# Ends, tables and registers at the hand-over from the batches to the routed tiles

## The diff under test

The ranks of the last batch are multiplied before its first routed block instead of after it, and VectorE reads them, and writes the ends of the classes, before it reads the attention's sums. SyncE sends the block behind all classes first, loads the ends in two multi-register loads instead of twelve single ones, and issues the end blocks behind them. The list of tiles is written before the low parts of `qn`. Tables are fetched one round ahead, after the rows of the first round; TensorE's first two rounds of registers are loaded inside the last batch's output stage. The first pieces of rows are shared out in another order between SyncE and ScalarE, and VectorE transposes the third tile before it adds the last batch's output.

```diff
--- before.py
+++ after.py
@@ -426,16 +426,13 @@
             rounds(sp, load, B)
 
             sp.wait_ge(zero_set, 3)
+            sp.dma_start(h_d[SENT:ROWS, :], tails).then_inc(zero_st, 16)
             sp.wait_ge(ends_rdy, 1)
-            for n in range(NCLS + 1):
-                if n < NCLS:
-                    g, k = divmod(n, NCLS // 2)
-                    j, i = PAIRS[k]
-                    end = sp.value_load(ends[0:1, 16 * g + 4 * j + i:16 * g + 4 * j + i + 1], min_val=0, max_val=SENT)
-                    tail = bass.ds(end, P)
-                else:
-                    tail = slice(SENT, ROWS)
-                sp.dma_start(h_d[tail, :], tails).then_inc(zero_st, 16)
+            for g in range(2):
+                end = nc.values_load_multi_w_load_instructions(ends[:, 16 * g + 1:16 * g + 12], [mybir.EngineType.SP], min_val=0, max_val=SENT,
+                                                               skip_runtime_bounds_check_because="a class ends inside its own rows")[1]
+                for j, i in PAIRS:
+                    sp.dma_start(h_d[bass.ds(end[4 * j + i - 1], P), :], tails).then_inc(zero_st, 16)
 
             sp.wait_ge(wexp_split, B)
             sp.wait_ge(infoi_rdy, 1)
@@ -443,24 +440,40 @@
             sp.wait_ge(hs_st, 16 * TB * B)
             sp.wait_ge(xT_rdy, 2 * (B - 1))
 
-            def tiles_in(q):
-
-                wait_apart(sp, tab_ld, 16 * TB * q)
-                rows_at = rows_of(mybir.EngineType.SP, q * TB, TB)
+            def table_in(q, t, at):
+                sp.dma_start(tab[:, bass.ds(q * TB + t, 1), :].rearrange("p t w -> p (t w)"),
+                             h_d[bass.ds(at, P), H1:HR].bitcast(i32)).then_inc(tab_ld, 16)
+
+            def tiles_in(q, ahead):
+
+                rows_at = rows_of(mybir.EngineType.SP, q * TB, 2 * TB if ahead else TB)
+                if ahead:
+                    wait_apart(sp, tab_ld, 16 * TB * (q + 1))
                 for t in range(TB):
-                    at = rows_at[t]
-                    if first_row(q) and t == 2:
-                        sp.wait_ge(qlo_rdy, DC * B)
                     wait_apart(sp, tr_done, TB * q + t - 3)
-                    pieces(sp, at, t, 0)
-                    sp.dma_start(tab[:, bass.ds(q * TB + t, 1), :].rearrange("p t w -> p (t w)"),
-                                 h_d[bass.ds(at, P), H1:HR].bitcast(i32)).then_inc(tab_ld, 16)
-
-            tiles_in(0)
+                    pieces(sp, rows_at[t], t, 0)
+                    if ahead:
+                        table_in(q + 1, t, rows_at[TB + t])
+
+            def first_tiles():
+                rows_at = rows_of(mybir.EngineType.SP, 0, 2 * TB)
+                pieces(sp, rows_at[0], 0, 0)
+                pieces(sp, rows_at[0], 0, 2)
+                sp.wait_ge(qlo_rdy, DC * B)
+                for t in (2, 3):
+                    pieces(sp, rows_at[t], t, 0)
+                for t in range(TB):
+                    table_in(0, t, rows_at[t])
+                sp.wait_ge(tab_ld, 16 * TB)
+                for t in range(TB):
+                    table_in(1, t, rows_at[TB + t])
+
+            first_tiles()
             sp.wait_ge(base_rdy, DC * B)
             sp.dma_start(out_rows(B - 1), res[:, :, :]).then_inc(base_st, 16)
-            with sp.Fori(1, NH) as q:
-                tiles_in(q)
+            with sp.Fori(1, NH - 1) as q:
+                tiles_in(q, True)
+            tiles_in(NH - 1, False)
 
         @block.tensor
         def _(pe):
@@ -499,6 +512,13 @@
                         mm = mm3(pe, bank[banks[half]][:, :], xnT_hi[:, c, t * P:(t + 1) * P], xnT_lo[:, c, t * P:(t + 1) * P],
                                  w1_hi[:, c, half * H1:(half + 1) * H1], w1_lo[:, c, half * H1:(half + 1) * H1], c == 0, c == DC - 1)
                 mm.then_inc(rh_done, 1)
+
+            expert_regs = [nc.alloc_registers(f"expert{n}", [mybir.EngineType.PE]) for n in range(2 * GT)]
+
+            def experts_in(q, half):
+
+                nc.regs_load(expert_regs[2 * TB * half:2 * TB * (half + 1)],
+                             experts_i[:, bass.ds(q * TB, TB), :].rearrange("p t n -> p (t n)"))
 
             def batch(b, last):
 
@@ -554,19 +574,26 @@
 
                 if first_row(b):
                     pe.wait_ge(w1_split, 2)
+                def ranks():
+
+                    pe.wait_ge(oh_rdy, b + 1)
+                    W = NSLOT
+                    pe.matmul(bank[5][:, 256:256 + TB * W], triones[:, 0, :], oh[:, :, :].rearrange("p t c -> p (t c)"),
+                              start=True, stop=False, skip_group_check=True)
+                    for n in range(TB, 0, -1):
+
+                        o = 256 + (TB + 1 - n) * W
+                        mm = pe.matmul(bank[5][:, o:o + n * W], triones[:, 1, :], oh[:, 0:n, :].rearrange("p t c -> p (t c)"),
+                                       start=False, stop=(n == 1), skip_group_check=True)
+                    mm.then_inc(rt_done, 1)
+
                 pe.wait_ge(eq_rdy, DC * (b + 1))
+                if last:
+                    ranks()
                 routed(0, (3, 4))
 
-                pe.wait_ge(oh_rdy, b + 1)
-                W = NSLOT
-                pe.matmul(bank[5][:, 256:256 + TB * W], triones[:, 0, :], oh[:, :, :].rearrange("p t c -> p (t c)"),
-                          start=True, stop=False, skip_group_check=True)
-                for n in range(TB, 0, -1):
-
-                    o = 256 + (TB + 1 - n) * W
-                    mm = pe.matmul(bank[5][:, o:o + n * W], triones[:, 1, :], oh[:, 0:n, :].rearrange("p t c -> p (t c)"),
-                                   start=False, stop=(n == 1), skip_group_check=True)
-                mm.then_inc(rt_done, 1)
+                if not last:
+                    ranks()
 
                 pe.wait_ge(phiq_rdy, DC * (b + 1))
                 pe.wait_ge(kstep, KS * b + 2)
@@ -631,6 +658,10 @@
                 pe.wait_ge(qlo_rdy, DC * (b + 1))
                 pe.wait_ge(hlo_rdy, HC * (b + 1))
                 for t in range(TB):
+                    if last and t == 2:
+                        pe.wait_ge(infoi_rdy, 1)
+                        experts_in(0, 0)
+                        experts_in(1, 1)
                     for c in range(DC):
                         mm3(pe, y(t), qn_hi[:, c, t * P:(t + 1) * P], qn_lo[:, c, t * P:(t + 1) * P],
                             m_hi[:, c, :], m_lo[:, c, :], False, False, True)
@@ -649,13 +680,6 @@
             pe.wait_ge(infoi_rdy, 1)
             pe.wait_ge(rsil_rdy, TB * B)
             pe.wait_ge(rg_rdy, TB * B)
-
-            expert_regs = [nc.alloc_registers(f"expert{n}", [mybir.EngineType.PE]) for n in range(2 * GT)]
-
-            def experts_in(q, half):
-
-                nc.regs_load(expert_regs[2 * TB * half:2 * TB * (half + 1)],
-                             experts_i[:, bass.ds(q * TB, TB), :].rearrange("p t n -> p (t n)"))
 
             def group(g, last):
                 tiles = LAST_TILES if last else GT
@@ -674,13 +698,12 @@
                             mm = mm3(pe, bank[t + n if apart else t][:, n * D:(n + 1) * D], rh_hi[t][:, j, :], rh_lo[t][:, j, :],
                                      wexp_hi[:, bass.ds(off, D)], wexp_lo[:, bass.ds(off, D)],
                                      (n == 0 or apart) and j == 0, j == HC - 1, True)
-                        if n == 0 and t % TB == 0 and not last:
+                        if n == 0 and t % TB == 0 and not last and not (first_row(g) and t == 0):
                             experts_in(2 * g + t // TB + 1, 1 - t // TB)
                         if n == 0 and apart:
                             mm.then_inc(half_done, 1)
                     mm.then_inc(sw_done, 1)
 
-            experts_in(0, 0)
             rounds(pe, group, NG)
 
         @block.scalar
@@ -808,7 +831,7 @@
                 if not last:
                     rows_at = rows_of(mybir.EngineType.Activation, g * GT + TB, GT)
                 for t in range(tiles):
-                    if not first_row(g) or t > 0:
+                    if not first_row(g) or t > 1:
                         if first_row(g) and t == 2:
                             act.wait_ge(y_done, DC * B)
                         high_tile(t, g)
@@ -820,14 +843,15 @@
             act.wait_ge(hs_st, 16 * TB * B)
             act.wait_ge(xT_rdy, 2 * (B - 1))
             rows_at = rows_of(mybir.EngineType.Activation, 0, TB)
-            for t in range(2):
+            pieces(act, rows_at[1], 1, 0)
+            pieces(act, rows_at[1], 1, 2)
+            act.wait_ge(qlo_rdy, DC * B)
+            for t in range(2, TB):
                 pieces(act, rows_at[t], t, 2)
             act.wait_ge(hid_done, HC * B)
             act.wait_ge(rh_done, TB * B)
             high_tile(0, 0)
-            act.wait_ge(qlo_rdy, DC * B)
-            for t in range(2, TB):
-                pieces(act, rows_at[t], t, 2)
+            high_tile(1, 0)
             rounds(act, group, NG)
 
         @block.vector
```

(23 more changed lines are left out.)

## The computation

```python
x = L0_attn_inputs_q                       # (16, 512, 256) float32
xn = _layernorm(x, axis=-1)
x = x + _L0_attn_ref(xn, ...) + _L0_ffn_ref(xn, ...)

# _L0_attn_ref: 16 heads of 16, linear attention
q = _feature_map(q); k = _feature_map(k)   # elu + 1
kv = jnp.einsum('bkhd,bkhm->bhdm', k, v)
out = jnp.einsum('bqhd,bhdm->bqhm', q, kv)
normalizer = jnp.maximum(jnp.einsum('bqhd,bkhd->bqh', q, k), EPS)
return (out / normalizer[..., None]).reshape(B, S, D) @ Wo + bo

# _L0_ffn_ref: a shared SwiGLU block, and one expert group of two, then two experts of its four
shared = _swiglu(flat @ w_in.T) @ w_out.T
h = _swiglu(flat @ w1.T)
for e in range(NUM_EXPERTS):
    routed = routed + h * w_se[:, e:e + 1] @ w2[e].T
return (shared + routed).reshape(Bs, Ts, C)
```

## Where the time went without the edit

| what | before |
|---|---|
| time, median of 3 runs | 906.42 us (905.39 to 907.65) |
| the profiled execution's own time | 906.74 us |
| its span | 904.8 us |
| TensorE (PE) busy | 887.8 us, 98% |
| VectorE (DVE) busy | 692.0 us, 76% |
| ScalarE (ACT) busy | 367.3 us, 41% |
| GpSimd (POOL) busy | 403.6 us, 45% |
| granted TensorE clock, mean | 0.996 |

### One profiled run, no edit

How to read it: one execution, slowest core, us unless ns; L and a number is a source line. 1 busy time by engine, 2 the same in 40 slices (tenths; PEclk the granted TensorE clock), 3 DMA queues, 4 the chain that set the end, 5 groups by cost and what they waited for, 6 DMA issues and landing times. The chain is left out here.

```text
span 904.8 us, 22781 instructions
## 1 busy us (share of the span) xinstructions
PE 887.8 (98%) x6982; PEld 799.6 (88%) x6983; DVE 692.0 (76%) x1816; ACT 367.3 (41%) x605; POOL 403.6 (45%) x486
## 2 busy tenths in 40 slices
PE   8999999999999999999999999999998999999996
PEld 7798988889898989898888989898988999999996
DVE  6878778787878687877778786968684888777774
ACT  5654544353535445354435254554531222222220
POOL 4754342433334253434243342424332666656754
PEclk9999999999999999999999999999999999999999
DMA  6432414131323323141313232332145888888880
GB/s 219 138 118 71 128 47 128 70 104 70 104 93 105 108 89 110 64 128 49 125 70 104 77 109 86 100 126 72 59 185 132 144 148 146 146 142 144 150 150 1
DMA packets 141992, 98.63 MB, mean 109 GB/s; under 512 B 53136, under 2 KB 133008, under 8 KB 141968
## 3 DMA queue, kind: packets, MB, share of 16 engines
q1 hardware_dynamic: 103584, 62.50, 24.3%
q0 software_dynamic: 15920, 25.32, 12.3%
q10 hardware_dynamic: 22464, 10.51, 4.9%
HBM read 53.29 MB, written 46.43 MB: 110 GB/s over the span
## 5 line engine op out<-in xcount | busy, mean ns | idle before, releaser
L1239 POOL TENSOR_TENSOR h_lo<-gated,h_hi 128x256 fp32r<-128x256 f32 x128 | 98.7, 793 | 137.9 <-ACT h_hi L721 137.9
L362 PE MATMUL bank<-xnT_hi,win_hi 128*128 128x512 f32 x256 | 102.1, 399 | 0.0
L362 PE MATMUL bank<-wone_hi,xnT_hi 128*128 128x512 f32 x256 | 101.5, 397 | 0.2 <-DVE relut L1042 0.2
L363 PE MATMUL bank<-xnT_lo,win_hi 128*128 128x512 f32 x256 | 100.4, 392 | 0.0
L364 PE MATMUL bank<-wone_hi,xnT_lo 128*128 128x512 f32 x256 | 99.7, 390 | 0.0
L363 PE MATMUL bank<-wone_lo,xnT_hi 128*128 128x512 f32 x256 | 99.6, 389 | 0.0
L364 PE MATMUL bank<-xnT_hi,win_lo 128*128 128x512 f32 x256 | 99.6, 389 | 0.0
L1263 POOL TENSOR_TENSOR res<-res,bo_t 128x256 f32<-128x256 f32 x64 | 47.2, 769 | 111.3 <-DMA res<-x 111.3
L1258 POOL DMA_INDIRECT h_d<-hrow,pos_i x64 | 63.1, 986 | 73.1 <-DVE hrow L988 38.3
L362 PE MATMUL bank<-wexp_hi,xnT_hi 128*128 x304 | 84.5, 278 | 2.0 <-DVE xnT_lo L1161 2.0
L364 PE MATMUL bank<-wexp_hi,xnT_lo 128*128 x304 | 84.0, 276 | 0.0
(11 more groups left out here) (204 smaller groups left out, 2693.2 us busy)
## 6 DMA issues: line engine op xcount, KB each, us to landing
res<-x SPq DMA_DIRECT2D x16, 512.0 KB, 3.6
out<-res SPq DMA_DIRECT2D x16, 512.0 KB, 2.8
xt<-x SPq DMA_DIRECT2D x15, 512.0 KB, 3.4
xn_d<-xt SPq DMA_DIRECT2D x15, 512.0 KB, 4.9
xt<-xn_d SPq DMA_DIRECT2D x60, 128.0 KB, 2.7
xt<-h_d SPq DMA_DIRECT2D x76, 64.0 KB
xt<-h_d ACTq DMA_DIRECT2D x76, 64.0 KB
kb<-h_d SPq DMA_DIRECT2D x76, 64.0 KB
```

What stands on the lines that cost most here:

```text
L362: e.matmul(to, w_hi, m_hi_, start=first_, stop=False, skip_group_check=free)
L363: e.matmul(to, w_hi, m_lo_, start=False, stop=False, skip_group_check=free)
L1239: ins = pool.tensor_tensor(h_lo[j][:, cols], gated[:, j % 2, cols], h_hi[j][:, cols].bitcast(f32), ALU.subtract)
```

## On the chip

Run time stayed within half a per cent, down by 0.24%.

| | before | changed |
|---|---|---|
| time, median of 20 runs each | 907.23 us (905.0 to 909.67) | 904.74 us (903.51 to 906.67) |
| ratio | 1 | 0.9976, 95% interval 0.997 to 0.9982 |
| the profiled execution's own time | 906.74 us | 905.23 us |
| its span | 904.8 us | 903.4 us |
| TensorE busy | 887.8 us | 887.8 us |

The change makes the kernel faster: the ratio of 0.9976 is 0.24% or 2.2 us, and the two medians are 2.5 us apart. The kernel before was timed again beside the changed one, so its median is no longer the 906.42 us of its first three runs. TensorE does the same work, so the gain is all in its idle time. These are its waits for data from 600 us on in the changed kernel, to be held against the earlier trace rows; columns: in total us, times, longest us.

What follows compares the result with a forecast made beforehand. TensorE was taken as the bound, working 887.8 of 904.8 us. Gains of 1.53, 0.43 and 0.17 us less costs of 0.2 and 0.3 made about 1.6 us, giving 904.8 us, range 903.3 to 906.6.

Steps and rivals of the forecast that it cites:

- The frame: Hand-over from sixteenth batch to routed tiles: only TensorE's idle time there can be won back, with 2.2 us the ceiling.
- this chain: Before the first tile: end blocks sent some 3 us earlier, so first row loads start near 678.6 us, not 681.88.
- The stop before the first tile: TensorE's wait for the first tile's low part, at the hand-over: 1.53 us, forecast to vanish.
- Back to back: SyncE's end blocks in the last batch: forecast to go out some 3 us earlier and without spaces between them.
- The ranks' own cost: Before the last batch's routed block: ranks wait for input finished only at 657.71 us, an estimated 0.2 us lost.
- TensorE's register loads inside the output stage: Last batch's output stage: sixteen loads inside a running stage instead of under a wait, 0.2 to 0.4 us lost.
- The first low part "near 684": First routed tile: its low part ready near 684 us, before TensorE ends the batch at 686.25.
- The later wait of 0.43 us: After the first tile: wait of about 0.4 us vanishes as tables no longer precede the next round's rows.
- a wait for `h_lo`: TensorE's wait on a low part at the hand-over, forecast to go: 0.17 us of the summed gain.
- The way to a slower kernel: Last batch: end-block burst crowds the scattered rows, gap grows by 3 us, giving 909.4 us; slower by over 0.3%: 0.04.

## Review

### Why the prediction was right, and which of its steps were not

The forecast was 904.8 us, and the kernel took 904.74. That the two meet so closely is luck: the forecast took 1.6 us off a first median of 906.42 us, while the kernel before, timed again, had 907.23, and the gain was 2.2 us by the ratio and 2.5 by the medians. The frame held: TensorE is busy 98% of the time, and only its stops at the hand-over from the last batch to the routed tiles could be won back.

**The main cause is the earlier place of the last batch's ranks.** The ranks are the places of the tokens inside their class, made by five short matmuls. They give the ends of the twelve classes; those give SyncE the places of the end blocks; and the first rows of the routed tiles may be read only when these blocks have landed. With the ranks moved alone, all else as before, the kernel took 904.87 us, ratio 0.9979 (0.9969 to 0.9989), as good as the whole change with 0.9976. With all of the change but the ranks, it took 908.08 us, ratio 1.001 (1.0001 to 1.0019). Counted from the first matmul of the last batch, the end blocks had landed 38.5 us on in the kernel before, 34.7 with the ranks moved alone, 34.7 with the whole change, and 38.9 with all of it but the ranks. The forecast named this chain; the first loads were forecast at 678.6 us and came at 679.26 in a trace that runs 0.63 us late, so just there.

**The stop before the first tile: right in size.** It was forecast to vanish, for 1.53 us. Matmul starts that were 1.81 us apart are 0.12 apart now.

**"Back to back" was wrong.** The forecast gave part of the credit to sending the end blocks at once behind multi-register loads. The two loads of eleven registers held SyncE for 2.5 and 4.1 us, so the twelve blocks left in two bursts of six, the first of them 2.7 us behind the ends (660.07 and 662.75). Single loads started sooner (1.05 us after the ends, with the ranks moved alone) and took 14.3 us for thirteen blocks instead of 11.4 for twelve, and these blocks landed no later than in the changed kernel, 34.7 us into the batch. With the ranks in their old place and the bursts kept, the last block left 0.7 us sooner than in the kernel before and landed 0.4 us later. So the denser issue bought nothing: from its issue the last block took 3.7 us to land in the kernel before and 3.2 with the ranks alone, but 5.0 in the changed kernel and 4.9 with the bursts and the old ranks. In the changed kernel the DMA engines' share was 0.92 to 1.02 in each microsecond from 672 to 677 us, and with the bursts and the old ranks 1.01 from 674 to 678, against 0.70 in the kernel before. That the transfers set the landing, and not the issue, is the reading that fits. The Trainium skill, DMA: Bandwidth & Descriptors, under Latency and other measured facts, has most of a transfer's fixed cost in the receipt of the write by the target memory. The traces agree in so far as 3.2 us or more passed from the last issue to the landing; how much of that is the receipt they don't show.

**The ranks' own cost: right.** 0.2 us was forecast, since the ranks, placed sooner, have to wait for their input. From the start of the batch to the normalizer's matmuls behind the first routed block it took 17.98 us before and 18.23 in the changed kernel, 0.25 more.

**TensorE's register loads inside the output stage, the batch's last: wrong.** They were priced at 0.2 to 0.4 us, a term that rested on no row. The stage took 8.98 us with them, and 8.98 with the loads put back behind it.

**The first low part "near 684": 2 us too early.** This is the low half of the first routed tile, which TensorE needs to start it. It was done at 686.65 us, 0.26 us ahead of TensorE's need. The rows were transposed by 683.43, but ScalarE, which makes the high part first, stood in front of it issuing eight transfers until 685.19 us. The stop was closed with next to nothing to spare. With the ranks moved alone, where ScalarE makes this high part before it issues the later tiles' loads, the low part was ready 0.7 us sooner, counted from the start of the batch (685.37 less 642.85, against 686.65 less 643.40).

**The later wait of 0.43 us was forecast to vanish and grew to 0.98.** It is TensorE's wait before the fifth tile. The reason given, that the tables no longer stand ahead of the next rows, did not hold: with the tables back in their round, the wait was 0.27 us, but the rows left SyncE no sooner and no later (1.57 against 1.65 us behind the last batch's store), and the kernel took 905.46 us, ratio 0.9984 (0.9975 to 0.9993). The loads themselves took 3.6 to 5.0 us from trace to trace. What sets that is open.

**A gain that the sum lacked: 1.1 us of small stops inside the first four tiles.** Leaving out the wait before the fifth, these tiles took 12.29 us before and 11.19 us after; the forecast had only 0.17 us of this, a wait for `h_lo`. Most of it, 0.7 us, was TensorE waiting for the low parts of the second and third tile. With the ranks moved alone no stop stood before the first tile, and these two stayed (0.56 and 0.44 us between matmul starts instead of 0.12); with all of the change but the ranks TensorE stopped for 2.44 us, and these two were gone. So the other orders of ScalarE and VectorE removed them, and not the closing of the first stop: in the changed kernel the two low parts are ready 1.1 and 0.9 us ahead of their tiles. The other 0.3 us stood where TensorE had to restart and where registers are loaded in the first tile. At the latter there were 0.29 us between starts in the kernel before, 0.24 with the registers put back into the changed kernel, and the usual 0.12 with the ranks moved alone.

So the sum came out near for partly wrong terms. The forecast gained 1.53 us at the first stop, 0.43 at the fifth tile and 0.17 at a wait for `h_lo`, and lost 0.2 for the ranks and 0.3 for the register loads. By the traces it is 1.7 gained at the first stop, 1.1 at the small ones and 0.1 in the output stage, and 0.55 lost at the fifth tile and 0.25 for the ranks. Against the kernel with the ranks moved alone, the rest of the change gained 1.0 us at the second and third tile and lost 0.4 us in the output stage and 0.4 before the fifth tile, and so hardly showed in the time.

**The way to a slower kernel did not come, though its mechanism did.** It was that the burst of end blocks would hold up the scattered rows by 3 us. The last scatter took 4.7 us from issue to landing in the changed kernel, against 3.1 in the kernel before and 3.3 with the ranks moved alone. This cost nothing, as these rows had landed at 677.9 us and the list of tiles, which let the first loads go, was written at 678.48. With TensorE's registers, or the tables, put back the scattered rows were even the last to land (3.6 and 4.0 us behind SyncE's last issue), and still ahead of the list.

### What to carry to other kernels

When an engine stops at the seam of two stages, follow the chain to the first value that it rests on, and compute that value sooner. Five short matmuls placed 2.6 us sooner won here as much as the whole change; the other edits around the same seam gained at one place and lost at another. Before an issue burst is made denser, ask whether the wait is for the issue or for the landing. When a small stop vanishes together with a large one, look for a run that has the one without the other before calling it a consequence. And price a stop of TensorE with the clock behind it: the one of 2.44 us here cost about 1.5 us more.

### What the runs showed of the hardware

- A stop of 2.44 us on TensorE, between stretches where it was full, was followed by 3.4 us at the lower of its two clock levels (0.50 of 2.4 GHz, matmul starts 0.21 us apart instead of 0.12), at a cost of about 1.5 us. It was seen in the one traced execution of the kernel with the ranks put back. The stop of 1.53 us in the kernel before left the granted clock at 1.00 in every window, as the rows below show, and so did that of 0.98 us in the changed kernel.

```profile
686.00:688.00 2.00, 0.47 (x4) 0.27 (x3) 1.28 (x2) 0.43 (x1) 0.00 (x0) 1.00 0.72 143
688.00:689.00 1.00, 1.00 (x10) 1.00 (x10) 0.00 (x0) 0.00 (x0) 0.00 (x0) 1.00 0.77 178
```

- The Trainium skill, TensorE: Matmul & The Clock Gate, under What's actually happening, has the clock at one of two levels and never between. The trace agrees: in that kernel two windows of 1 us have means of 0.62 and 0.67, at the two ends of the slow stretch, with 0.50 between them, and single matmuls are 0.21 or 0.12 us apart.
- Eleven registers loaded by SyncE from SBUF in one go took 2.5 us in the changed kernel when no end block was on its way, and 4.1 us when six were (4.8 with the ranks put back). Twelve single loads in the kernel before took 0.26 to 0.58 us each. Sixteen registers loaded by TensorE between matmuls of the output stage took no time that its timeline shows. Eight loaded in the first tile put the next matmul 0.17 us late in the kernel before, 0.12 with the registers put back into the changed kernel, and not at all with the ranks moved alone.
- The rows of the fifth tile (two transfers of 64 KB from SyncE, with two from ScalarE ahead of them) were ready for VectorE 3.6 to 5.0 us after SyncE's issue in six traces. What sets the spread is open.
- Of the end blocks (258 KB each, stored to DRAM by SyncE) the last landed 3.2 to 3.7 us behind its issue where blocks left about 1.2 us apart, and 4.9 to 5.0 where six left about 0.6 us apart.
